# A transformer block on one core: q, k and v stored as f32 and split into high and low parts head by head

## What was changed

DRAM holds q, k and v once, as f32. In the projection stage the blocks are copied or rotated into stage buffers without a split. In the attention stage one head ahead, the f32 rows of a head are loaded into a single buffer and split there: q at slot 1 and k at slot 4 of the head before (high part on ScalarE, low part on GpSimd), v at slot 10 (high part on ScalarE, low part on VectorE). The DRAM layout of v becomes one of heads. The diff, cut to its core:

```diff
+Q_SPLIT, K_SPLIT, V_SPLIT = 1, 4, 10
...
-    qk_d = nc.dram_tensor("qk_rows", [B, 8, P, 2, T], F32, kind="Internal").ap()
-    v_d = nc.dram_tensor("v_rows", [B, NT, P, 2, H * DH], F32, kind="Internal").ap()
+    qk_d = nc.dram_tensor("qk_rows", [B, 8, P, T], F32, kind="Internal").ap()
+    v_d = nc.dram_tensor("v_rows", [B, H, P, NT, DH], F32, kind="Internal").ap()
...
-        qk_stage = placed("qk_stage", PLACE["qk_stage"], [P, QK_STAGES, 2, CW], F32R)
-        v_stage = placed("v_stage", PLACE["v_stage"], [P, V_STAGES, 2, CW], F32R)
+        qk_stage = placed("qk_stage", PLACE["qk_stage"], [P, QK_STAGES, CW])
+        v_stage = placed("v_stage", PLACE["v_stage"], [P, V_STAGES, CW])
...
-                sp.dma_start(v_d[b, c * TILES + j], v_stage[:, index % V_STAGES].bitcast(F32)
+                sp.dma_start(v_d[b, :, :, c * TILES + j, :].rearrange("h p d -> p h d"),
+                             v_stage[:, index % V_STAGES, :].rearrange("p (h d) -> p h d", h=H)
                              ).then_inc(v_out[index % V_STAGES], 16)
...
+            def load_v(g):
...
+                if g > 0:
+                    sp.wait_ge(v_lo_made, g)
...
+                sp.dma_start(v_f32(g)[:], v_d[b, h]).then_inc(v_in, 16)
...
-            def rotated_high(n, j):
-                for e, kind in enumerate("EO"):
-                    out = stage_free(n, kind, j)
-                    act.wait_ge(rotated_done, n * 4 + 2 * j + e + 1)
-                    act.activation(out, rot[:, e, :], ACT.Copy).then_inc(rot_hi_done, 1)
...
+            def q_high(g):
+                act.wait_ge(q_in, 48 * (g + 1))
...
+                act.activation(q[g % 2][:, 0, :], q_f32(g)[:], ACT.Copy).then_inc(q_hi_made, 1)
...
+                if g + 1 < HEADS and slot >= 0:
+                    if at == Q_SPLIT:
+                        q_high(g + 1)
+                    if at == K_SPLIT:
+                        k_high(g + 1)
+                    if at == V_SPLIT:
+                        v_high(g + 1)
...
-                elif kind == "S":
-                    slot = qk_index(n, kind, j) % QK_STAGES
-                    dve.wait_ge(skip_hi_done, n * 4 + j + 1)
-                    dve.tensor_tensor(qk_stage[:, slot, 1, :], ps, qk_stage[:, slot, 0, :].bitcast(F32), ALU.subtract
-                                      ).then_inc(skip_lo_done, 1)
...
+            def v_low(g):
+                dve.wait_ge(v_hi_made, g + 1)
+                dve.tensor_tensor(v[g % 2][:, :, 1, :], v_f32(g)[:], v[g % 2][:, :, 0, :].bitcast(F32), ALU.subtract
+                                  ).then_inc(v_lo_made, 1)
...
-            def rotated_low(n, j):
                 for e, kind in enumerate("EO"):
-                    slot = qk_index(n, kind, j) % QK_STAGES
-                    pool.wait_ge(rot_hi_done, n * 4 + 2 * j + e + 1)
-                    pool.tensor_tensor(qk_stage[:, slot, 1, :], rot[:, e, :], qk_stage[:, slot, 0, :].bitcast(F32),
-                                       ALU.subtract).then_inc(rot_lo_done, 1)
+                    index = qk_index(n, kind, j)
+                    if index >= QK_STAGES:
+                        pool.wait_ge(qk_out[index % QK_STAGES], 16 * (index // QK_STAGES))
+                    pool.tensor_tensor(qk_stage[:, index % QK_STAGES, :], products[:, e, :], products[:, 2 + e, :],
+                                       ALU.subtract if e == 0 else ALU.add).then_inc(rotated_done, 1)
+
+            def q_low(g):
+                pool.wait_ge(q_hi_made, g + 1)
+                pool.tensor_tensor(q[g % 2][:, 1, :], q_f32(g)[:], q[g % 2][:, 0, :].bitcast(F32), ALU.subtract
+                                   ).then_inc(q_lo_made, 1)
...
+                if at == Q_SPLIT and 0 <= g < HEADS - 1:
+                    q_low(g + 1)
+                if at == K_SPLIT and 0 <= g < HEADS - 1:
+                    k_low(g + 1)
...
+                if at == V_SPLIT and 0 <= g < HEADS - 1:
+                    v_low(g + 1)
```

More of the change, by code:

```diff
@@ L53 @@
     "wqk_hi": 3, "wqk_lo": 19, "wv_hi": 35, "wv_lo": 43, "hT1": 51, "hT0": 67,
-    "xt": 83, "xn": 99, "mr": 115, "cos": 123, "sin": 127, "products": 131, "rotated": 139,
[1 row of a table removed]
+    "xt": 83, "xn": 99, "mr": 115, "cos": 123, "sin": 127, "products": 131, "first": 161, "later": 73, "later_v": 123,
[1 row of a table added]
     "q0": 179, "k0": 187, "v0": 195, "q1": 99, "k1": 107, "v1": 3, "probs": 81, "wo_hi": 11, "wo_lo": 19,
@@ L163, in build @@
         products = placed("rope_products", PLACE["products"], [P, 4, CW])
-        rot = placed("rotated", PLACE["rotated"], [P, 2, CW])
-        qk_stage = placed("qk_stage", PLACE["qk_stage"], [P, QK_STAGES, 2, CW], F32R)
-        v_stage = placed("v_stage", PLACE["v_stage"], [P, V_STAGES, 2, CW], F32R)
+        qk_stage = placed("qk_stage", PLACE["qk_stage"], [P, QK_STAGES, CW])
+        v_stage = placed("v_stage", PLACE["v_stage"], [P, V_STAGES, CW])
+        q_first, k_first = placed("q_first", PLACE["first"], [P, T]), placed("k_first", PLACE["first"] + 4, [P, T])
+        v_first = placed("v_first", PLACE["first"] + 8, [P, NT, DH])
+        q_later, k_later = placed("q_later", PLACE["later"], [P, T]), placed("k_later", PLACE["later"] + 4, [P, T])
+        v_later = placed("v_later", PLACE["later_v"], [P, NT, DH])
         q = [placed(f"q{j}", PLACE[f"q{j}"], [P, 2, T], F32R) for j in range(2)]
@@ L243, in build @@
         products_done, rotated_done = sem("rope_products_done"), sem("rotated_done")
-        rot_hi_done, rot_lo_done = sem("rotated_hi_done"), sem("rotated_lo_done")
-        skip_hi_done, skip_lo_done = sem("skip_hi_done"), sem("skip_lo_done")
-        v_hi_done, v_lo_done = sem("v_hi_done"), sem("v_lo_done")
+        skip_done, v_done = sem("skip_copied"), sem("v_copied")
         qk_out = [sem(f"qk_stage{j}_stored") for j in range(QK_STAGES)]
         v_out = [sem(f"v_stage{j}_stored") for j in range(V_STAGES)]
-        qk_in = [sem(f"qk{j}_loaded") for j in range(2)]
-        v_in = [sem(f"v{j}_loaded") for j in range(2)]
+        q_in, k_in, v_in = sem("q_loaded"), sem("k_loaded"), sem("v_loaded")
+        q_hi_made, k_hi_made, v_hi_made = sem("q_hi_made"), sem("k_hi_made"), sem("v_hi_made")
+        q_lo_made, k_lo_made, v_lo_made = sem("q_lo_made"), sem("k_lo_made"), sem("v_lo_made")
         wo_in, wo_hi_made, wo_lo_made = sem("wo_loaded"), sem("wo_hi_made"), sem("wo_lo_made")
@@ L282, in three, with q_f32, k_f32, v_f32 @@
             return pe.matmul(out, a_lo, b_hi, start=False, stop=stop)
+        def q_f32(g):
+            return q_first if g < 2 else q_later
+        def k_f32(g):
+            return k_first if g < 2 else k_later
+        def v_f32(g):
+            return v_first if g < 1 else v_later
         def column(r, m, b):
@@ L329, in store_qk @@
                 if kind == "S":
-                    sp.wait_ge(skip_lo_done, n * 4 + j + 1)
+                    sp.wait_ge(skip_done, n * 4 + j + 1)
                 else:
-                    sp.wait_ge(rot_lo_done, n * 4 + 2 * j + (kind == "O") + 1)
-                sp.dma_start(qk_d[b, WEIGHT_COLUMN[kind, j], :, :, c * CW:(c + 1) * CW],
-                             qk_stage[:, index % QK_STAGES].bitcast(F32)).then_inc(qk_out[index % QK_STAGES], 16)
+                    sp.wait_ge(rotated_done, n * 4 + 2 * j + (kind == "O") + 1)
+                sp.dma_start(qk_d[b, WEIGHT_COLUMN[kind, j], :, c * CW:(c + 1) * CW], qk_stage[:, index % QK_STAGES, :]
+                             ).then_inc(qk_out[index % QK_STAGES], 16)
             def store_v(n, j):
@@ L338, in store_v @@
                 index = n * TILES + j
-                sp.wait_ge(v_lo_done, index + 1)
-                sp.dma_start(v_d[b, c * TILES + j], v_stage[:, index % V_STAGES].bitcast(F32)
+                sp.wait_ge(v_done, index + 1)
+                sp.dma_start(v_d[b, :, :, c * TILES + j, :].rearrange("h p d -> p h d"),
+                             v_stage[:, index % V_STAGES, :].rearrange("p (h d) -> p h d", h=H)
                              ).then_inc(v_out[index % V_STAGES], 16)
@@ L351, in load_wmod, with stored_qk, load_rows @@
                                  ).then_inc(wmod_in[j], 16)
[L353 to L360, removed]
+            def stored_qk(b):
                 for slot in range(QK_STAGES):
                     sp.wait_ge(qk_out[slot], 16 * stored_before(8 * 2 * (b + 1), slot, QK_STAGES))
[L363 to L368, removed]
+            def load_rows(tile, first, b, h, loaded):
+                skip = slice(h % 2 * ROT, (h % 2 + 1) * ROT)
+                sp.dma_start(tile[0:HALF], qk_d[b, first, h * HALF:(h + 1) * HALF]).then_inc(loaded, 16)
+                sp.dma_start(tile[HALF:ROT], qk_d[b, first + 1, h * HALF:(h + 1) * HALF]).then_inc(loaded, 16)
+                sp.dma_start(tile[ROT:P], qk_d[b, first + 2 + h // 2, skip]).then_inc(loaded, 16)
@@ L370, in load_v, with load_q, load_k @@
+            def load_q(g):
+                b, h = divmod(g, H)
+                if g > 0:
```

(114 more changed lines are left out.)

7 lines of the change are left out of this document (removed), and 2 rows, old and new, of the table PLACE.

## What the kernel has to compute

```python
B, T, D, H, DH, INTER = 8, 1024, 512, 4, 128, 2048
h = layernorm(x) * (1 + ca) + sa                 # sa, ca, ga, sb, cb, gb from silu(c) @ wmod
q, k, v = h @ wq, h @ wk, h @ wv                 # per head; q and k: rotary on half of the columns
s = (q / sqrt(DH)) @ (k / sqrt(DH)).T            # causal mask
x = x + ga * ((softmax(s) @ v) @ wo)
h = layernorm(x) * (1 + cb) + sb
x = x + gb * (relu(h @ W1 + b1) @ W2 + b2)
```

## The kernel as it stood

| | before |
|---|---|
| time, median of 3 runs (lowest to highest) | 2897.66 us (2895.03 to 2903.52) |
| the profiled execution: its own time, its span | 2895.76 us, 2893.6 us |
| busy: PE, DVE, ACT, POOL | 95%, 46%, 37%, 32% |
| moved by DMA | 337.03 MB, 116 GB/s over the span |
| read from DRAM, written to DRAM | 200.47 MB, 134.35 MB |
| store of a q or k stage buffer, of a v stage buffer | 512 KB each, 7.5 and 7.6 us to landing |

### Its profile

How to read it: one execution, slowest core, us unless ns; L and a number is a source line. 1 busy time by engine, 2 the same in 40 slices (tenths; PEclk the granted TensorE clock), 3 DMA queues, 4 the chain that set the end, 5 groups by cost and what they waited for, 6 DMA issues and landing times.

```text
span 2893.6 us, 33944 instructions
## 1 busy us (share of the span) xinstructions
PE 2753.2 (95%) x13064; PEld 2260.7 (78%) x13064; DVE 1317.7 (46%) x2204; ACT 1057.3 (37%) x1997; POOL 938.5 (32%) x691
## 2 busy tenths in 40 slices
PE   3899988799999999999989999999999999999999
PEld 2677777678888888888768888888888888888887
DVE  4455555456666666666643332323332323333231
ACT  2333332235555555554533332323322323323232
POOL 2444444346555555554531111111111111110110
PEclk7999999899999999999999999999999999999999
DMA  5999989977766666667440001011010110010100
GB/s 169 255 260 219 229 241 246 265 213 220 177 172 174 173 171 171 173 171 177 130 150 33 17 20 33 30 33 33 4 34 30 33 33 20 18 33 30 33 19 15
DMA packets 216609, 337.03 MB, mean 116 GB/s; under 512 B 40304, under 2 KB 106096, under 8 KB 208256
## 3 DMA queue, kind: packets, MB, share of 16 engines
q1 hardware_dynamic: 216448, 334.87, 42.8%
HBM read 200.47 MB, written 134.35 MB: 116 GB/s over the span
## 4 chain that ended last, share of the span: by engine, by line
PE 82%; DMA 7%; DVE 6%; SPq 2%; POOL 2%; ACT 1%; issue 1%; ACTq 0%; DVEq 0%
PE banks L280 26%; PE banks L282 25%; PE banks L281 25%; DMA qk_rows<-qk_stage 5%; PE banks L641 4%; DVE hT_lo L1037 1%; DVE neg_max L1071 1%; SPq L316 1%; POOL qk_stage L1287 1%; DVE pT_lo L1088 1%; DMA ln_stats<-mean_rstd 1%; DVE oT_lo L1098 1%; PE banks L624 1%; DVE qk_stage L1060 1%; POOL mean_rstd L1269 1%
## 5 line engine op out<-in xcount | busy, mean ns | idle before, releaser
L1172 DVE TENSOR_TENSOR aT_lo<-relu,aT_hi 128x512 fp32r<-128x512 f32 x256 | 189.7, 741 | 900.3 <-ACT aT_hi L908 900.2
L1293 POOL TENSOR_SCALAR probs<-probs,inv_sum 128x512 f32<-128x512 f32 (+6 forms) x256 | 400.9, 1574 | 359.6 <-DVE inv_sum L1078 356.2
L907 ACT ACTIVATE relu<-banks,b_columns 128x512 f32<-128x512 f32 x256 | 176.6, 690 | 782.5 <-PE banks L282 782.4
L280 PE MATMUL banks<-h2T_hi,w_hi 128*128 128x512 f32 x1024 | 399.4, 390 | 11.6 <-DVE h2T_lo L1166 11.6
L282 PE MATMUL banks<-h2T_hi,w_lo 128*128 128x512 f32 x1024 | 399.6, 390 | 0.0
L281 PE MATMUL banks<-h2T_lo,w_hi 128*128 128x512 f32 x1024 | 399.6, 390 | 0.0
L282 PE MATMUL banks<-aT_hi,w_lo 128*128 128x512 f32 x1024 | 398.5, 389 | 0.0
L280 PE MATMUL banks<-aT_hi,w_hi 128*128 128x512 f32 x1024 | 398.3, 389 | 0.0
L281 PE MATMUL banks<-aT_lo,w_hi 128*128 128x512 f32 x1024 | 398.3, 389 | 0.0
L840 ACT ACTIVATE pT_hi<-banks 128x512 fp32r<-128x512 f32 (+3 forms) x384 | 188.2, 490 | 306.0 <-PE banks L641 306.0
L280 PE MATMUL banks<-hT_hi,wqk_hi 128*128 128x512 f32 x512 | 210.7, 412 | 83.2 <-DVE hT_lo L1037 83.2
(11 more groups left out here) (125 smaller groups left out, 4902.5 us busy)
## 6 DMA issues: line engine op xcount, KB each, us to landing
qk_rows<-qk_stage SPq DMA_DIRECT2D x128, 512.0 KB, 7.5
v_rows<-v_stage SPq DMA_DIRECT2D x64, 512.0 KB, 7.6
v<-v_rows SPq DMA_DIRECT2D x64, 512.0 KB, 5.5
xn<-in_x SPq DMA_DIRECT2D x16, 1024.0 KB, 10.6
xt<-in_xT SPq DMA_DIRECT2D x16, 1024.0 KB, 12.2
q<-qk_rows SPq DMA_DIRECT2D x64, 256.0 KB, 6.6
q<-qk_rows SPq DMA_DIRECT2D x32, 512.0 KB, 8.3
k<-qk_rows SPq DMA_DIRECT2D x64, 256.0 KB, 9.4
```

What stands on the lines that cost most here:

```text
L280: pe.matmul(out, a_hi, b_hi, start=start, stop=False)
L907: act.activation(relu[:, i % 2, :], a_ps[i % 2], ACT.Relu, bias=b1_cols[:, i:i + 1])
L1172: dve.tensor_tensor(aT_lo[:, i % 2, :], relu[:, i % 2, :], aT_hi[:, i % 2, :].bitcast(F32), ALU.subtract).then_inc(a_lo_done, 1)
L1293: pool.tensor_scalar(p, p, inv_sum[:, g % 2, i:i + 1], None, ALU.mult).then_inc(norm_done, 1)
```

## Measured

New time over old: 0.9766, so faster.

The changed kernel takes 2829.68 us (median of 4 runs, 2828.15 to 2833.97) against 2899.06 us (median of 4, 2895.03 to 2903.52): a ratio of 0.9766, 95% interval 0.975 to 0.9782, or 69 us less.

The account below looks back on a forecast made before the run. The prediction took the tensor engine to be held up in the projection stage by matmuls waiting for hT_lo, behind late stores. It summed 2898 - 50 (projections) + 10 (attention) = 2858 us, range 2834 to 2884 us.

Parts of the forecast that it names:

- Where the time would come from: Projection stage: the tensor engine is held up there, and the change gives that time back, 50 us.
- I count 50 us back: Projection stage: the 58 us lost, less a few for clock and start of the stage, come back.
- The three stretches from 145 to 600 us: Projection stage: 455 us for 1743 matmuls that are 397 us of work at 0.228 us each, 58 us lost.
- for clock and start: Projection stage: a few us of the 58 us not regained, for clock and the stage's start.
- the loading of the weights: Start of the projection stage: claimed to be set by the weights' loading; part of the few us taken off 58 us.
- the waits of ScalarE for stored buffers: Projection stage: 62.1 us of in-order ScalarE waiting for unlanded stores, said to stand behind 44.7 us of matmuls awaiting hT_lo.
- halved bytes keep the rings from running dry: Projection stage: with store bytes halved and three splits per block pair gone, a chunk should cost its matmuls; 50 us back.
- The cost in the attention stage: Attention stage: VectorE's split, up to 2.5 us against a slot of about 2 us, delays pT_lo; 0.3 us a head, 10 us.
- The strongest way to the other side: Attention stage: three splits a head each hold the tensor engine 0.7 us; 65 us over 31 heads, about 2913 us; slower 0.08.

## Looking back

### Why the prediction was right in direction and too small

The main cause of the 69 us: before the change VectorE split the unrotated blocks of q and k in the projection stage, and the split of the block at position 9 of a chunk's 12 waited, through ScalarE's copy, for a stage buffer whose store landed late. The last two low parts of the next chunk's h (hT_lo) stood behind that split in VectorE's queue; TensorE waited for them, and ran its next matmuls at the lower clock. The change takes that split off VectorE. In the old kernel, with all bytes and all splits kept, making those low parts ahead of the split gave 2845.67 us, 51 of the 69 us. In the changed kernel, with every buffer stored twice and the stores made late, a wait on VectorE, without any work, for ScalarE's copy of each unrotated block took the time from 2857.52 to 2902.7 us.

- Where the time would come from was right: the projection stage, 621.0 us before and 548.0 us after, with TensorE's waits for hT_lo behind the start gone (0.8 us left) and the granted clock back from 0.93 to 1.00.
- The step that failed in size is the term "I count 50 us back" for the projection stage: it gave 73.0 us, which took the time below the range. The three stretches from 145 to 600 us, reckoned at 58 us, gave 59.5 (261 matmuls more at 0.228 us), and nothing had to be taken off "for clock and start": the clock came back with the waits. The rest lies outside of the rows that were summed: from 72 to 145 us, put down to the loading of the weights, TensorE ran 300 matmuls after the change and 257 before, 43 x 0.228 = 9.8 us; some 4 us more are in the rest of the stage.
- The step that failed in mechanism: that the waits of ScalarE for stored buffers hold up the copies that make h behind it, and that halved bytes keep the rings from running dry. In the chunk that was followed, ScalarE had made all of the next chunk's high parts by 434.07 us and stood for a buffer from there to 439.46 us, and in the kernel's text this copy comes behind all of them in every chunk; so what stands ahead of the prediction, that such a wait holds up the making of h, isn't so for this copy. The wait went to TensorE through VectorE. With the rotated blocks made late in the changed kernel ScalarE still stood 50.7 us for buffers, and the time was 2831.52 us. With every buffer of the changed kernel stored twice it was 2835.87 us; with only the bytes halved in the old kernel 2879.42 us. So bytes are worth 18 us where the chain is there, and 6 us where it isn't. ScalarE's waits for stored buffers did go with the change, mostly by an earlier issue: the first store of the rotated pair leaves 9.9 us after the chunk's first product in place of 16.0, and with half of its bytes lands 11.8 us later in place of 12.7 (medians of the first 14 chunks).
- The parts don't add up, since the loss needs two things at once, a late buffer and a split ahead of h. Take away either and most comes back: an earlier store of the rotated pair, by order alone in the old kernel, gave 47 us; the split out of the way gave 51 us. What the old kernel with the split out of the way still lacks (projections of 571.9 us against 548.0) isn't settled in full; 12.5 us of it are waits of TensorE for PSUM banks that the splits free. Nor is the 22 us that doubled bytes and late stores together cost the changed kernel without any wait on VectorE (2857.52 us, and 2835.87 with the bytes alone).
- The cost in the attention stage was sized well, in part by luck: 10 us were forecast (0.3 us a head, from a VectorE split longer than a slot of some 2 us), 7.6 us measured. The split took 1225 ns, shorter than a slot, not the 2.5 us reckoned from hT_lo, and GpSimd's 2390 ns, not 2.8 us. TensorE's waits for the low parts of the probabilities (pT_lo) in that stage did grow, from 21.9 to 27.0 us, 5.1 of the 7.6 us. Which of the three splits of a head causes them wasn't tried. The lines, before and after:

```profile
PE banks L280 <- DVE pT_lo L1088: 21.9, 44, 4.0
...
PE banks L283 <- DVE pT_lo L1137: 27.0, 45, 4.0
```

- The strongest way to the other side, 65 us lost in attention by late high and low parts of the probabilities (0.7 us for each of three splits of a head), didn't happen.

### What to carry to other kernels

A wait in an in-order queue is paid by whatever stands behind it, so follow the chain through every engine to the instruction that was late, and check, by the timeline, that the engine you blame hadn't already done its part: here ScalarE's waits for late buffers, 50.7 us of them, cost nearly nothing by themselves (2831.52 against 2829.68 us), and VectorE's queue carried them on. Before moving data or work, try the order: one changed loop on VectorE, with all bytes and splits kept, gave 51 of the 69 us. And when a loss is read from some stretches of a stage, sum over the whole of the stage, its start too.

### What was not expected of the hardware

- A DMA share of 0.91 at 233 GB/s, from 300 to 450 us before the change, looked like a full DMA. It wasn't: with every buffer of the changed kernel stored twice the same stretch moved 286 GB/s at a share of 1.06, and TensorE ran without a gap.
- The store that is issued right behind the four small stores of the statistics (1 KB each) landed 13.74 us after its issue where the median was 7.5 us, and with half of its bytes still 11.90 us where the median was 4.0 us. The small stores ahead of it aren't shown to be the reason: with this store issued ahead of them in the old kernel it still took 3.7 to 16.5 us over the first 14 chunks, median 11.0, and 12.7 behind them. It gained by its earlier issue; why it lands slowly stays open.
- The same VectorE instruction, hT_lo of 128x512, has a median of 1778 ns in the changed kernel and 693 ns in the changed kernel with late, doubled stores and VectorE made to wait for ScalarE's copies (2902.7 us). There 31 of the 64 ran while no GpSimd instruction did, median 693 ns, and the other 33 beside one, median 1778 ns. The Trainium skill, SBUF — State Buffer, section "SBUF: two separate sides", says that a VectorE operation with two SBUF inputs and a GpSimd operation that reads SBUF lock each other out for a whole instruction; the medians agree with it. The slower hT_lo cost the changed kernel next to nothing: between 145 and 1100 us TensorE waited 0.8 us for it.
- The Trainium skill, PSUM — Partial Sum Buffer, section "Engine vs sequencer instructions", calls the queues of ScalarE, VectorE and GpSimd strictly first in, first out; in that run of 2902.7 us hT_lo waited 123.8 us on VectorE for ScalarE's copies, which it doesn't read, only because a wait for them was put ahead of it, and this agrees with it.
